# A transformer layer with top-2 experts: routing unit by unit with index of maximum, integer return rows, and moved weight splits

## The edit

Every unit of two tiles is a routing group of its own, 8 groups instead of 6. The experts of the two largest logits come from an index-of-maximum instruction, which replaces the comparisons against a reversed count. GpSimd sends two tiles a step from the first group on, until step 40. Return rows are stored in the dispatched rows as integers and used as scatter offsets where they lie, without VectorE's conversion into `ret`; the load of expert e+4 waits for the scatter of expert e. ScalarE makes the 24 upper weight parts one a step from step 6 on. GpSimd's twelve lower parts are made three before the scatter of each of the experts 0 to 3.

```diff
-GROUPS = [(0, 2), (2, 4), (6, 4), (10, 2), (12, 2), (14, 2)]
+GT = 2
+GROUPS = [(2 * u, 2) for u in range(NU)]
-SENDS_LAST = [0, 2, 4, 0, 2 * NT]
-SPLIT_ACT = 8
+SPLIT_FROM = 6
...
-    d[:, D + 1] = 2 * T + np.arange(E * CAP)
+    d[:, D + 1] = (2 * T + np.arange(E * CAP)).astype(np.int32).view(np.float32)
...
                 if e >= 4:
                     sp.wait_ge(ye_done, 3 * (e - 3))
-                    sp.wait_ge(ret_done, 2 * (e - 3))
+                    sp.wait_ge(returned[e % 2], 48 * ((e - 4) // 2 + 1))
...
-            gp.tensor_scalar(x2a[:, :, D + 1], small[:, SM_TOK:SM_TOK + NT], 1.0, 0.0, ALU.mult, ALU.add).then_inc(return_rows, 1)
+            gp.tensor_scalar(x2a[:, :, D + 1].bitcast(I32), small[:, SM_TOK:SM_TOK + NT], 1.0, 0.0, ALU.mult, ALU.add).then_inc(return_rows, 1)
...
-                gp.wait_ge(label_done, i + 1)
-                link(gp.tensor_scalar(f, pos[:, :, 0:n], -float(CAP), float(E * CAP), ALU.mult, ALU.add))
-                link(gp.tensor_tensor(f, f, table(SM_FLAT, i), ALU.subtract))
+                gp.wait_ge(which_done, 2 * i + 2)
+                link(gp.tensor_scalar(flat[:], which[:, :, 0:2].rearrange("p t k -> p k t"), float(CAP), -1.0, ALU.mult, ALU.add))
+                link(gp.tensor_tensor(flat[:], flat[:], table(SM_FLAT, i), ALU.subtract))
...
-                now = 1 if s < SPU * NU else 2 if s < SPU * (NU + 1) else SENDS_LAST[min(s - SPU * (NU + 1), 4)]
+                now = 2 if s < SPU * (NU + 2) else 2 * NT
...
-            for n in range(SPLIT_VE, 3 * E):
-                w_split_third(n)
-
+            gp.wait_ge(xeT_split, 1)
 
             for e in range(E):
+                for n in range(SPLIT_VE + 3 * e, min(SPLIT_VE + 3 * e + 3, 3 * E)):
+                    w_split_third(n)
                 gp.wait_ge(ye_done, 3 * (e + 1))
-                gp.wait_ge(ret_done, 2 * (e + 1))
                 for j in range(3):
                     n = P if j < 2 else 64
                     gp.indirect_dma_start(
-                        back, bass.IndirectOffsetOnAxis(ap=ret[0:n, e % 4, j:j + 1], axis=0),
+                        back, bass.IndirectOffsetOnAxis(ap=xe[0:n, e % 4, j, D + 1:D + 2].bitcast(I32), axis=0),
                         ye[0:n, e % 2, j, :], None).then_inc(returned[e % 2], 16)
...
-            for n in range(SPLIT_ACT, 3 * E):
-                w_high(n)
-
...
-                link(ve.tensor_tensor(w, g.unsqueeze(1).to_broadcast(both),
-                                      top[:, 0:n, 0:2].rearrange("p t k -> p k t").unsqueeze(3).to_broadcast(both), ALU.is_equal))
-                link(ve.tensor_tensor(w, w, rev.unsqueeze(1).to_broadcast(both), ALU.mult))
-                for k in range(2):
-                    link(ve.tensor_reduce(pos[:, k, 0:n], w[:, k], AX, ALU.max))
-                    link(ve.tensor_tensor(pick[:, k, 0:n], pos[:, k, 0:n].unsqueeze(2).to_broadcast([P, n, E]),
-                                          rev.to_broadcast([P, n, E]), ALU.is_equal))
-                    if k == 0:
-
-                        link(ve.scalar_tensor_tensor(out=w[:, 1], in0=pick[:, 0, 0:n], scalar=-2.0 * E, in1=w[:, 1],
-                                                     op0=ALU.mult, op1=ALU.add))
-                ve.tensor_tensor(label[:, 0:n], pick[:, 0, 0:n], pick[:, 1, 0:n], ALU.add).then_inc(label_done, 1)
+                link_all([ve.max(top[:, t, :], lg[:, t, :]) for t in range(GT)])
+                ve.tensor_tensor(gap[:], top[:, :, 1], top[:, :, 0], ALU.subtract).then_inc(gap_done, 1)
+                ve.max_index(which[:, 0, :], top[:, 0, :], lg[:, 0, :]).then_inc(which_done, 1)
+                ve.max_index(which[:, 1, :], top[:, 1, :], lg[:, 1, :]).then_inc(which_done, 1)
+                ve.wait_ge(which_done, 2 * i + 2)
+                iota = small[:, SM_IOTA:SM_IOTA + E].unsqueeze(1).to_broadcast([P, GT, E])
+                link_all([ve.tensor_tensor(pick[:, k], which[:, :, k].unsqueeze(2).to_broadcast([P, GT, E]), iota,
+                                           ALU.is_equal) for k in range(2)])
+                ve.tensor_tensor(label[:], pick[:, 0], pick[:, 1], ALU.add).then_inc(label_done, 1)
...
-                if e >= 4:
-                    ve.wait_ge(returned[e % 2], 48 * ((e - 4) // 2 + 1))
-                ve.wait_ge(xe_in[e % 4], 32 * (e // 4 + 1))
-                ve.tensor_copy(ret[:, e % 4, 0:2], xe[:, e % 4, 0:2, D + 1]).then_inc(ret_done, 1)
-                ve.tensor_copy(ret[0:64, e % 4, 2:3], xe[0:64, e % 4, 2, D + 1:D + 2]).then_inc(ret_done, 1)
...
 def split_in(s):
 
-    n = s // SPU
-    return n if s % SPU == SPU - 1 and n < SPLIT_ACT else None
+    n = s - SPLIT_FROM
+    return n if 0 <= n < 3 * E else None
```

More of the change, by code:

```diff
@@ L28 @@
 I32 = mybir.dt.int32
+U32 = mybir.dt.uint32
 P = 128
@@ L54 @@
 STEPS = SPU * (NU + 3)
-SENDS_LAST = [0, 2, 4, 0, 2 * NT]
 LOW_P_GP = [n for n in range(SPU * (NU - 1)) if n % SPU != 3]
 HEADS = [{"ve": [0], "act": [2], "gp": [1, 3]}, {"ve": [0], "act": [1, 2], "gp": [3]}]
-SPLIT_ACT = 8
+SPLIT_FROM = 6
 SPLIT_VE = 12
-SM_HEAD, SM_ROW, SM_REV, SM_TOK, SM_DUMP, SM_FLAT, SM = 0, 4, 8, 16, 32, 64, 96
+SM_HEAD, SM_ROW, SM_IOTA, SM_TOK, SM_DUMP, SM_FLAT, SM = 0, 4, 8, 16, 32, 64, 96
 LAG = 3
@@ L105, in constants @@
     f[:, P + SM_ROW:P + SM_ROW + HG] = (p[:, None] % 32) // HD == np.arange(HG)
-    f[:, P + SM_REV:P + SM_REV + E] = E - np.arange(E)
+    f[:, P + SM_IOTA:P + SM_IOTA + E] = np.arange(E)
     token = p[:, None] + P * np.arange(NT)
@@ L111, in constants @@
         f[:, P + SM_DUMP + k * NT:P + SM_DUMP + (k + 1) * NT] = E * CAP + k * T + token
-        f[:, P + SM_FLAT + k * NT:P + SM_FLAT + (k + 1) * NT] = E * CAP + k * T + token + 1
+        f[:, P + SM_FLAT + k * NT:P + SM_FLAT + (k + 1) * NT] = E * CAP + k * T + token
     c["c_f32"] = f
     d = np.zeros((E * CAP, ROW), np.float32)
-    d[:, D + 1] = 2 * T + np.arange(E * CAP)
+    d[:, D + 1] = (2 * T + np.arange(E * CAP)).astype(np.int32).view(np.float32)
     c["c_disp"] = d
@@ L196, in layer_kernel @@
         rows = sb("rows", [P, D + E], F32, actx)
[L197 to L203, removed]
-        base = sb("base", [P, E], F32, actx)
[L205 to L210, removed]
+        lg = sb("lg", [P, GT, E], F32, actx)
+        tmp = sb("tmp", [P, 2, GT, E], F32, actx)
+        pick = sb("pick", [P, 2, GT, E], F32, actx)
+        top = sb("top", [P, GT, E], F32, actx)
+        which = sb("which", [P, GT, E], U32, actx)
+        label = sb("label", [P, GT, E], BF16, actx)
+        seq = sb("seq", [P, GT, E], F32, actx)
+        base = sb("base", [P, E], F32, actx)
+        slot = sb("slot", [P, 2, GT], F32, actx)
+        flat = sb("flat", [P, 2, GT], F32, actx)
+        valid = sb("valid", [P, 2, GT], F32, actx)
+        gap = sb("gap", [P, GT], F32, actx)
+        egap = sb("egap", [P, GT], F32, actx)
+        wgt = sb("wgt", [P, 2, GT], F32, actx)
         index = sb("index", [P, 2, NT], I32, actx)
@@ L225, in layer_kernel @@
         ye = sb("ye", [P, 2, 3, D], F32, ectx)
-        ret = sb("ret", [P, 4, 3], I32, ectx)
         y01 = sb("y01", [P, B, 2, TR, D], F32, ectx)
@@ L269, in layer_kernel @@
         var_done, rstd_done, x2_done, x2b_done = map(sem, ("var_done", "rstd_done", "x2_done", "x2b_done"))
-        gap_done, egap_done, label_done = map(sem, ("gap_done", "egap_done", "label_done"))
+        gap_done, egap_done, which_done, label_done = map(sem, ("gap_done", "egap_done", "which_done", "label_done"))
         slot_done, index_done, rows_done, return_rows = map(sem, ("slot_done", "index_done", "rows_done", "return_rows"))
@@ L277, in layer_kernel @@
         ab_filled, gate_done, h_done, h_hi_done, h_split = map(sem, ("ab_filled", "gate_done", "h_done", "h_hi_done", "h_split"))
-        w3_done, yT_done, yb_filled, ye_done, ret_done = map(sem, ("w3_done", "yT_done", "yb_filled", "ye_done", "ret_done"))
+        w3_done, yT_done, yb_filled, ye_done = map(sem, ("w3_done", "yT_done", "yb_filled", "ye_done"))
         returned = [sem("returned_even"), sem("returned_odd")]
@@ L430, in _ @@
             gp.wait_ge(mT_rows, 2)
-            gp.tensor_scalar(x2a[:, :, D + 1], small[:, SM_TOK:SM_TOK + NT], 1.0, 0.0, ALU.mult, ALU.add).then_inc(return_rows, 1)
-            gp.tensor_scalar(x2b[:, :, D + 1], small[:, SM_TOK:SM_TOK + NT], float(T), 1.0, ALU.add,
+            gp.tensor_scalar(x2a[:, :, D + 1].bitcast(I32), small[:, SM_TOK:SM_TOK + NT], 1.0, 0.0, ALU.mult, ALU.add).then_inc(return_rows, 1)
+            gp.tensor_scalar(x2b[:, :, D + 1].bitcast(I32), small[:, SM_TOK:SM_TOK + NT], float(T), 1.0, ALU.add,
                              ALU.mult).then_inc(return_rows, 1)
@@ L469, in prepare_indices @@
             def prepare_indices(i):
-                n = GROUPS[i][1]
-                f = flat[:, :, 0:n]
-                gp.wait_ge(label_done, i + 1)
-                link(gp.tensor_scalar(f, pos[:, :, 0:n], -float(CAP), float(E * CAP), ALU.mult, ALU.add))
```

(24 more changed lines are left out.)

## The computation

```python
x = layernorm(x + attention(x))            # softmax over |q - k| <= 16
gate_logits = xt @ Wg + bg                 # 2048 tokens, 8 experts
top_v, top_i = top_k(gate_logits, 2)
label = one_hot(top_i, E).sum(1)
seq = cumsum(label, 0) * label             # place of a token in its expert
valid = (seq > 0) & (seq <= 320)
disp = rows of xt scattered to expert * 320 + seq - 1
h = silu(disp @ W1) * (disp @ W2)          # per expert, 128 -> 512
out = h @ W3                               # 512 -> 128
y = sum over both choices of softmax(top_v) * out[token's slot]
x = layernorm(x + y)
```

## Baseline

| | |
|---|---|
| time, median of 3 (lowest to highest) | 291.05 us (289.77 to 291.83) |
| span of the profiled execution | 289.0 us |
| busy: TensorE, VectorE, ScalarE, GpSimd | 177.8, 200.4, 137.4, 173.9 us |
| share of the chain that ended last: VectorE, issue, GpSimd, TensorE, DMA, ScalarE | 32, 23, 20, 14, 6, 3% |
| twelve lower weight parts on GpSimd (L440), sum | 14.71 us |
| load of one expert's rows, issue to landing | 2.3 us |
| scatter to `returned` (L548), x24, mean | 941 ns |
| scatter to `dispatched` (L498), x16 and x16, means | 1075 and 1002 ns |

### One profiled run, no edit

How to read it: one execution, slowest core, us unless ns; L and a number is a source line. 1 busy time by engine, 2 the same in 40 slices (tenths; PEclk the granted TensorE clock), 3 DMA queues, 4 the chain that set the end, 5 groups by cost and what they waited for, 6 DMA issues and landing times.

```text
span 289.0 us, 5352 instructions
## 1 busy us (share of the span) xinstructions
PE 177.8 (62%) x1808; PEld 141.0 (49%) x1808; DVE 200.4 (69%) x574; ACT 137.4 (48%) x290; POOL 173.9 (60%) x235
## 2 busy tenths in 40 slices
PE   1358969698896978689474042002499999991000
PEld 0034746475664856458364042002389999981000
DVE  1237497979999799997975564852957677781282
ACT  3136479658465754747442110940145666650034
POOL 7153377475596945969468776889901444347282
PEclk9999568859577565857555555555759999997555
DMA  6487789584013840000001000104000222001744
GB/s 181 153 202 210 229 246 335 172 228 137 2 57 113 241 140 2 10 11 31 9 21 37 20 29 28 37 28 98 5 0 3 71 54 57 27 23 41 200 111 130
DMA packets 31242, 26.96 MB, mean 93 GB/s; under 512 B 2544, under 2 KB 27888, under 8 KB 31088
## 3 DMA queue, kind: packets, MB, share of 16 engines
q1 hardware_dynamic: 27312, 22.13, 26.5%
q0 software_dynamic: 1792, 3.44, 3.7%
q10 hardware_dynamic: 2112, 1.05, 1.2%
HBM read 16.89 MB, written 11.06 MB: 97 GB/s over the span
## 4 chain that ended last, share of the span: by engine, by line
DVE 32%; issue 23%; POOL 20%; PE 14%; DMA 6%; ACT 3%; SPq 1%; POOLq 0%; ACTq 0%; DVEq 0%
POOL returned L548 8%; POOL dispatched L498 5%; DVE nmax L823 4%; DVE ret L889 3%; DVE vx_lo L726 3%; DVE nmax L828 2%; DVE o L756 2%; PE s_bank L964 2%; PE s_bank L958 2%; PE t_bank L984 2%; POOL rstd L521 2%; DMA y<-returned 2%; DMA half<-c_half 2%; PE t_bank L979 1%; DVE qk_lo L719 1%
## 5 line engine op out<-in xcount | busy, mean ns | idle before, releaser
L548 POOL DMA_INDIRECT returned<-ye,ret x24 | 22.6, 941 | 34.9 <-DVE ye L898 29.7
L616 ACT ACTIVATE p<-t_bank 128x512 f32<-128x512 f32 x32 | 19.0, 593 | 27.6 <-PE t_bank L984 27.4
L310 POOL TENSOR_TENSOR p_lo<-p,p_hi 128x512 f16<-128x512 f32 x21 | 24.3, 1161 | 12.3 <-ACT p_hi L617 11.7
L446 POOL TENSOR_TENSOR o_lo<-o,o_hi 128x256 f16<-128x256 f32 x32 | 23.1, 721 | 13.9 <-ACT o_hi L567 13.8
L663 ACT ACTIVATE gate<-s_bank 128x320 f32<-128x320 f32 x32 | 14.0, 437 | 24.0 <-PE t_bank L1126 24.0
L823 DVE TENSOR_REDUCE nmax<-s_bank 128x8 f32<-128x512 f32 x32 | 21.6, 678 | 4.9 <-PE s_bank L964 4.9
L567 ACT ACTIVATE o_hi<-o 128x256 f16<-128x256 f32 x32 | 13.3, 416 | 24.6 <-DVE o L756 20.2
L908 DVE TENSOR_TENSOR h<-gate,t_bank 128x320 f32<-128x320 f32 x32 | 15.4, 483 | 13.4 <-ACT gate L663 13.4
L463 POOL TENSOR_SCALAR qx<-q,f32c 96x512 f16<-96x512 f16 x24 | 16.6, 699 | 10.2 <-DMA q<-qk_parts 10.0
L1001 PE MATMUL o_bank<-vx_hi,p_hi 128*128 128x66 f16 x128 | 21.4, 232 | 1.7 <-DVE p_lo L310 1.5
L958 PE MATMUL s_bank<-half 32*128 32x512 bf16 x32 | 15.7, 490 | 10.0 <-POOL qx L463 8.8
(11 more groups left out here) (159 smaller groups left out, 672.0 us busy)
## 6 DMA issues: line engine op xcount, KB each, us to landing
w_raw<-W SPq DMA_DIRECT2D x24, 256.0 KB, 5.5
qk_parts<-qk_hi SPq DMA_DIRECT2D x8, 256.0 KB, 2.1
returned<-zero SPq DMA_DIRECT2D x1, 2048.0 KB, 13.2
y<-returned SPq DMA_DIRECT2D x8, 256.0 KB, 4.6
q<-qk_parts SPq DMA_DIRECT2D x12, 128.0 KB, 2.7
k<-qk_parts SPq DMA_DIRECT2D x12, 128.0 KB
dispatched<-c_disp SPq DMA_DIRECT2D x1, 1300.0 KB, 7.0
xe<-dispatched SPq DMA_DIRECT2D x8, 130.0 KB, 2.3
```

The source lines that it names most:

```text
L310: engine.tensor_tensor(p_lo[:, n % 2, :], p32[:, n % 2, :], p_hi[:, n % 2, :], ALU.subtract).then_inc(p_lo_done[n % 2], 1)
L446: gp.tensor_tensor(o_lo[:, j].rearrange("p s (g c) -> p s g c", g=NG), o32[:, n % 2, :].rearrange("p (g s c) -> p s g c", g=NG, s=2), o_hi ...
L548: gp.indirect_dma_start(back, bass.IndirectOffsetOnAxis(ap=ret[0:n, e % 4, j:j + 1], axis=0), ye[0:n, e % 2, j, :], None).then_inc(returne ...
```

## Measured

The changed kernel takes 303.59 us (median of 4, 298.96 to 306.19), the kernel before 290.84 us on the same chips: slower.

A forecast was written before the change was run, and what follows sets the result against it. The prediction named no single bound; it took attention, hand-over and experts to change: 291.05 - 6.7 (hand-over) + 4.5 (experts) + 4 (attention) - 3 (behind attention) = about 290. It predicted 289.8 us, range 283 to 296.

The forecast's parts named there:

- The hand-over gives 6.7 us: Hand-over to the experts: conversion gone and splits spread over four experts, 4.3 us plus an estimated 2.4 us less.
- no stop of 4.3 us: Hand-over: the matmuls no longer stand idle for the h behind VectorE's conversion of the return rows, 4.3 us less.
- The 2.4 us put down to the clock: First experts: TensorE, no longer interrupted, should leave its low clock (mean 0.57) sooner, an estimated 2.4 us less.
- The splits only delay the scatters: Experts: three GpSimd splits of 1.23 us between two scatters, about 1 us for each of experts 5, 6 and 7.
- The late loads of experts 4 to 7 cost 4.5 us: Experts: loads wait until scatters land, 2 us for expert 4, about 1 us each for 5 to 7, counted as +4.5.
- Attention grows by 4 us: Attention: five groups put some 2 us more on VectorE; six sends, two index rounds, sixteen weight copies move in: +4.
- The earlier sends give 3 us behind attention: Behind attention: six sends no longer hold up the last variance and output parts, 3 us less.
- The named way to the slow side: Attention: two sends a step overload GpSimd, four units grow 2 to 3 us each: 296 us; slower by over 1%: 0.31.

The follow-up runs named there:

- all three edits: Changed kernel with 24 lower parts on VectorE, eight buffers of expert rows, upper weight parts back behind attention: 284.40 us, ratio 0.9821 to the kernel before.

## Review

### Why the prediction was wrong

The prediction, 289.8 us in 283 to 296, gave the changed kernel a small gain; it is 3.5% slower. Its right part is the hand-over, its wrong part what the moved work meets elsewhere. The main cause of the slowdown is in the experts: GpSimd's lower weight parts, put there by the change, hold an instruction of VectorE, `h_lo`, for over 4 us three times, and the loads of experts 4 to 7 come late behind the scatters. From the first to the last scatter the changed kernel needs 60.1 us where the kernel before needed 43.0; with the lower parts moved to VectorE and eight buffers of rows (and ScalarE's weight copies back) it needs 42.5. With these two causes and a third in attention taken away, and the rest of the change kept, the kernel takes 284.4 us, 1.8% less than before.

- **The hand-over gives 6.7 us: right.** The conversion that stood for 8.56 us is gone, and with the three causes removed the stretch from the load of the rows to the first scatter fell from 26.4 to 19.8 us, by 6.6. In the changed kernel it fell to 19.5. The reason given, no stop of 4.3 us and an earlier rise of TensorE's clock, agrees with the traces: the matmuls reach the upper level of the clock 9.3 us after the load in the changed kernel, 19.8 us after it before. The 2.4 us put down to the clock were not measured by themselves.

- **The splits only delay the scatters: this is the step that failed.** The prediction said that "three splits of 1.23 us now stand between two scatters" and counted GpSimd's time alone; what the splits do to VectorE beside them it put at nothing, without a reason. The scatters hardly waited for the splits. What waited was VectorE: three times an h_lo, the difference of two tensors in SBUF, the on-chip memory, stood for over 4 us instead of 0.48. With all lower parts on VectorE the kernel is 6.8 us faster by the ratios (296.69 us against 303.59 by the medians). With fills of the same length in place of the splits, which write SBUF and read nothing, in the kernel without the three causes, h_lo stays at 0.48 us and the time at 284.36 us, so what it takes is that GpSimd reads. The rows of before already held a warning: the conversion of 8.56 us, of 128 x 2 elements, ended with GpSimd's splits, at 209.67 us against 209.65, while the same conversion for the next expert, with no split beside it, took 0.16 us. The prediction took it as a fault of the conversion that leaves with it; wherever the splits go, the VectorE instructions beside them have to be looked at again. The Trainium skill states the rule (SBUF — State Buffer, Who interferes with whom): a VectorE instruction with two SBUF inputs contends with a GpSimd instruction that reads SBUF, not with one that only writes it. The traces agree: h_lo has two SBUF inputs and stood for 4.21 us beside splits and 0.48 beside fills; two instructions with one input in SBUF and one in PSUM, the memory that TensorE writes, kept 0.49 us beside the splits, xeT_lo in the kernel before (the first row) and h in the changed one (the second). The conversion has a single input, in SBUF, so that sentence does not explain why it stood, and no run here does; the third row is the short one, from the kernel before.

```profile
200.71 0.49 DVE L884 TENSOR_TENSOR xeT_lo<-m_bank,xeT_hi 128x320 fp32r<-128x320 f32 x1 [9.16 <-ACT xeT_hi L649]
...
207.81 0.49 DVE L887 TENSOR_TENSOR h<-gate,t_bank 128x320 f32<-128x320 f32 x1 [2.53 <-ACT gate L657]
...
211.47 0.16 DVE L889 CAST ret<-xe 128x2 int32<-128x2 f32 x1
```

- **The late loads of experts 4 to 7 cost 4.5 us: right in mechanism, too small in the changed kernel.** The prediction worked it out from the landing of the scatter and of the load, as 2 us for expert 4 and about 1 us for each of the three others, which add up to 5 and not 4.5. With the splits on VectorE, where no h_lo is held, TensorE waits 2.63 and 1.96 us for these rows, 4.6 in all. In the changed kernel, with h_lo held as well, it waits 8.7 us. With eight buffers, so that no load waits, the kernel is 4.5 us faster by the ratios and 6.4 by the medians. What the prediction left out is the clock: after the wait of 2.63 us TensorE ran 7.6 us at a mean of 0.57, work that takes an estimated 4.3 us at 1.00. The 4.6 us of waits and these 3.3 come near the 8.2 us by which that kernel's way from the first to the last scatter, 50.7 us, exceeds the 42.5 without late loads.

- **Attention grows by 4 us: too small, and for another reason.** The prediction named VectorE's additional groups, GpSimd's sends and ScalarE's copies. The variance of the sixth unit begins at 143.38 us before and at 150.43 in the changed kernel, 7.0 later. With the change's groups and sends but ScalarE's weight copies back where they were it begins at 145.00, and with all copies in attention but begun six steps later at 145.74 (both without the causes in the experts; 284.4 and 285.3 us): the named work costs 2.4 us there. The rest, 4.7 us, is a wait: in step 8 ScalarE asked for the third weight piece, which was issued behind 3.3 MB of presets, and stood 7.0 us with the exponentials behind it. The three profiled kernels that have this wait end attention at 180.7 to 183.1 us, the four that keep the change's groups but lack it at 175.2 to 176.1, the kernel before at 176.3. In the time it is worth 3.0 us by the ratios and 6.0 by the medians; its size is the least settled of the three. The wait was 7.0, 8.1 and 8.4 us in the three traces that have it.

- **The earlier sends give 3 us behind attention: the amount came out.** From the variance of the sixth unit to that of the eighth the kernel needed 32.9 us before, 30.3 after the change and 30.2 with the three causes away. That it is the sends was not tried by itself.

- **The named way to the slow side, GpSimd overloaded by two sends in a step: not what happened.** It was to lengthen each of four units of attention by 2 to 3 us; sends and index rounds alone left the end of attention where it was.

The sum then is: the change's own gain of 5.2 us, against 15.3 us by the ratios for the three causes together (6.8, 4.5 and 3.0 one by one), 10.1 us slower, which is the measured 3.5%. The sizes of the three are uncertain by some 3 us each: the intervals of the ratios are 0.9 to 1.7% wide, and by the medians they are 6.9, 6.4 and 6.0, together 19.2.

### What to carry to other kernels

When work is moved to GpSimd, list what VectorE runs beside it: here an instruction with both inputs in SBUF (h_lo) stood until GpSimd's reading instructions had ended, and one that takes an input from PSUM (h) did not. When a slow instruction is removed because another engine held it, ask which instruction will stand in its place once the other engine's work has moved. Before an engine is told to do work early, look up when its data lands and what was put in the queue ahead of it; and when a buffer is freed by a later event than before, work out the loop from that event back to its next use.

### What the runs showed of the hardware beyond that

- The hold lasted through a whole train of GpSimd instructions, not one: h_lo stood 4.21 us beside three splits of 1.25 us run back to back, and before the change the conversion stood 8.56 us beside the last seven of the twelve.
- TensorE's granted clock fell after short waits. In the kernel with ScalarE's weight copies back, which waits 2.1 to 2.2 us for the rows of each of experts 4 to 7, its mean from 225 to 258 us was 0.81; without these waits and with no h_lo held (all three edits) 0.98. The two rows, in this order:

```profile
225.00:258.00 33.00, 26.71 (x140) 24.96 (x140) 23.27 (x43) 12.45 (x33) 20.00 (x18) 0.81 0.13 36
...
225.00:258.00 33.00, 28.27 (x189) 26.45 (x187) 22.25 (x58) 17.35 (x45) 15.94 (x18) 0.98 0.09 28
```

- The clock in the middle of attention did not set the time there. From 80 to 180 us its mean was 0.60 before the change, 0.50, the lower level throughout, with all three edits, and 0.60 with the upper weight parts in attention from step 12. The last two have the same groups and sends, and their attention ends at 175.2 and 176.0 us, before the change at 176.3. What held the clock down in one of them was not tried.
